# A two-layer attention and expert kernel: the fp32 products of an attention turn in three groups, the other engines' turn reordered, the keys split by GpSimd

### What does this kernel compute?

```python
def _L0_xattn_ref(q, k, v):
    ...
    scale = 1.0 / jnp.sqrt(jnp.float32(D))
    scores = jnp.einsum('bkgsd,bktd->bkgst', qh, kh) * scale
    attn = jax.nn.softmax(scores, axis=-1) / DROPOUT
    out = jnp.einsum('bkgst,bktd->bkgsd', attn, vh)

def _L0_ffn_ref(hidden_states, router_w, gate_w, up_w, down_w):
    ...
    probs = jax.nn.softmax(logits.astype(jnp.float32), axis=-1)
    rw, sel = jax.lax.top_k(probs, TOP_K)
    rw = rw / jnp.sum(rw, axis=-1, keepdims=True)
    def body(acc, expert):
        gw, uw, dw, e = expert
        w_tok = jnp.sum(jnp.where(sel == e, rw, 0.0), axis=-1)
        h = jax.nn.silu(x @ gw.T) * (x @ uw.T)
        y = h @ dw.T
        return (acc + w_tok[:, None] * y, None)
    ...
x = x + _L0_xattn_ref(_layernorm(x, axis=-1), ctx_512, ctx_512)
x = x + _L0_ffn_ref(_layernorm(x, axis=-1), L0_ffn_router_w, L0_ffn_gate_w, L0_ffn_up_w, L0_ffn_down_w)
```

### What was edited?

TensorE's turn is reordered. The fp32 work stood in five places of a turn: the sums' transposes with the sums over values in step 0, the second transposes in step 3 behind the query transposes, the router's transposes in step 4, the second sums in step 5, and the logits in step 6 between two groups of query transposes. It now stands in three: step 0 as it was, the second transposes with the router's transposes in step 2, and the logits with the second sums in step 5. The ranks move from step 1 of the next turn to step 7 of the same one.

For this, the banks are shared in another way: bank 1 takes all query transposes for the maxima, bank 0 all transposes of the sums. VectorE's routing and second norm, and ScalarE's copies, take new steps that fit the order. The first norm is spread over more turns. The high part of the keys and their joining, in turns 0 to 2, move from VectorE to GpSimd, as one multiplication and one addition over 128 x 1024. The first chunk's keys stay on VectorE. The matmuls on the identity that only fill time in the two turns after the last batch (BUSY_AT) go from 15 to 20, and seven of the 16 casts of the down weights are made within these turns instead of four.

```diff
@@ -57,10 +57,16 @@
 DOWN_PARTS = 16
-DOWN_HIGH_AT = {(B, 7): range(0, 3), (B + 1, 2): range(3, 4)}
-BUSY_AT = {(B, 3): 3, (B, 4): 2, (B, 6): 2, (B + 1, 0): 3, (B + 1, 4): 2, (B + 1, 6): 3}
+DOWN_HIGH_AT = {(B, 4): range(0, 3), (B + 1, 4): range(3, 7)}
+BUSY_AT = {(B, 0): 3, (B, 2): 2, (B, 5): 4, (B, 7): 5, (B + 1, 2): 2, (B + 1, 5): 4}
 TABLE_FIRST = 13
-NORMS_AT = {0: 2, UNROLL - 1: 3}
+STATS, AGGRS, NEWTON = ("stats0", "stats1", "stats2", "stats3"), ("aggr0", "aggr1", "aggr2", "aggr3"), ("sq", "corr", "rstd", "shift")
+NORMS_AT = {}
+for turn, chunk in ((-1, 1), (0, 2), (1, 3)):
+    NORMS_AT.update({(turn, u): [(chunk, STATS[u])] for u in range(4)})
+    NORMS_AT[turn, 4] = [(chunk, name) for name in AGGRS]
+    NORMS_AT[turn, 5] = [(chunk, "ve")]
+    NORMS_AT[turn, 7] = [(chunk, name) for name in NEWTON]
 RESULTS_FROM = FIRST_PAGES + RING + TOP_K
...
@@ -242,7 +248,8 @@
         ps = stack.enter_context(nc.psum_tensor("ps", [P, 8, 512], F32))
-        qt_ps = [ps[:, n, :] for n in (0, 1)]
+        qexp_ps = [ps[:, n, :] for n in (0, 1)]
+        qmax_ps, back_ps = ps[:, 1, :], ps[:, 0, :]
         max_ps = [ps[:, n, :] for n in (2, 3)]
...
@@ -502,26 +509,36 @@
         def _(pe):
-            def transpose_q(b, q, done):
+            def transpose_q(b, q, to, done):
                 for g in range(G):
                     src = qrow[:, b.slot, q, g, :, :, :].rearrange("p j n d -> p (j n d)")
-                    last = nc.tensor.transpose(qt_ps[q][:, g * S:(g + 1) * S].bitcast(F32R), src, identr[:, :])
+                    last = nc.tensor.transpose(to[:, g * S:(g + 1) * S].bitcast(F32R), src, identr[:, :])
                 last.then_inc(done, 1)
             def queries_for_max(b, q):
-                pe.wait_ge(query_p.sem, query_p.at("blank", b))
-                if live(b.plus(-3)):
-                    pe.wait_ge(divide_v.sem, divide_v.at(f"att{q}", b.plus(-3)))
-                transpose_q(b, q, qmax_t)
+                if q == 0:
+                    pe.wait_ge(query_p.sem, query_p.at("blank", b))
+                if q:
+                    pe.wait_ge(qmax_copied, b.times(NQ, q))
+                elif live(b.plus(-2)):
+                    pe.wait_ge(qexp_copied, b.times(NQ, -NQ))
+                elif live(b.plus(-1)):
+                    pe.wait_ge(qmax_copied, b.times(NQ))
+                transpose_q(b, q, qmax_ps, qmax_t)
             def queries_for_exp(b, q):
                 pe.wait_ge(max_taken, b.times(KVH, G * (q + 1)))
-                if live(b.plus(1)):
-                    pe.wait_ge(qmax_copied, b.times(NQ, NQ + q + 1))
-                else:
-                    pe.wait_ge(divide_v.sem, divide_v.at(f"att{q}", b.plus(-2)))
-                transpose_q(b, q, qexp_t)
+                if q:
+                    if live(b.plus(1)):
+                        pe.wait_ge(qmax_copied, b.times(NQ, 2 * NQ))
+                    else:
+                        pe.wait_ge(qexp_copied, b.times(NQ))
+                elif live(b.plus(-2)):
+                    pe.wait_ge(divide_v.sem, divide_v.at("att1", b.plus(-2)))
+                elif live(b.plus(-1)):
+                    pe.wait_ge(qexp_copied, b.times(NQ, 1 - NQ))
+                transpose_q(b, q, qexp_ps[q], qexp_t)
             def scores_for_max(b, u):
...
@@ -560,10 +577,14 @@
                 pe.wait_ge(sums_copied, b.times(NQ, q + 1))
-                if live(b.plus(1)):
-                    pe.wait_ge(qexp_copied, b.times(NQ, NQ + q + 1))
+                if q:
+                    pe.wait_ge(divide_v.sem, divide_v.at("att0", b))
+                elif live(b.plus(1)):
+                    pe.wait_ge(qexp_copied, b.times(NQ, NQ + 1))
+                else:
+                    pe.wait_ge(divide_v.sem, divide_v.at("att1", b.plus(-1)))
                 for g in range(G):
-                    last = nc.tensor.transpose(qt_ps[q][:, g * S:(g + 1) * S], otrans[:, q, g * S:(g + 1) * S], ident)
+                    last = nc.tensor.transpose(back_ps[:, g * S:(g + 1) * S], otrans[:, q, g * S:(g + 1) * S], ident)
                 last.then_inc(sums_back, 1)
...
@@ -608,22 +629,23 @@
                         do(queries_for_exp, b, 1)
-                        do(route_rank, b.plus(-3))
+                    if u == 2:
+                        do(transpose_sums, b.plus(-1), 1)
+                        do(route_transpose, b.plus(-2))
                     if u == 3:
                         do(queries_for_max, b.plus(2), 0)
-                        do(transpose_sums, b.plus(-1), 1)
-                    if u == 4:
-                        do(route_transpose, b.plus(-2))
                     if u == 5:
+                        do(route_logits, b.plus(-2))
                         do(sum_values, b, 0)
                         do(queries_for_exp, b.plus(1), 0)
-                        do(route_logits, b.plus(-2))
+                    if u == 7:
+                        do(route_rank, b.plus(-2))
                         do(queries_for_max, b.plus(2), 1)
                     if (b.k, u) in BUSY_AT:
-                        if (b.k, u) == (B, 3):
+                        if (b.k, u) == (B, 0):
                             pe.wait_ge(max_taken, KVH * B)
...
@@ -901,44 +913,36 @@
                 for u in range(KVH):
-                    if u == 7:
+                    if u == 6:
                         do(choose, b2, "top")
                     do(take_max, b.plus(1), u)
-                    if b.k in NORMS_AT:
-                        norm1_piece(NORMS_AT[b.k], u)
-                    if 0 <= b.k < B // UNROLL - 1 and u == 1:
-                        high_keys(b.k + 1)
-                    if 0 <= b.k < B // UNROLL - 1 and u == 6:
-                        join_parts(b.k + 1)
-                    if b.k == -1 and u >= UNROLL:
-                        norm1(1, norm1_v.names[u - KVH])
+                    for c, name in NORMS_AT.get((b.k, u), ()):
+                        norm1(c, name)
                     if u == 0:
-                        do(norm2, b2, "sq")
-                    if u == 1:
-                        do(norm2, b2, "corr")
-                        do(reciprocals, b1, 0)
-                        do(norm2, b2, "rstd")
-                        do(divide, b1, 0)
-                        do(norm2, b2, "shift")
                         do(places, b3, "at")
-                    if u == 2:
                         do(places, b3, "pos")
                         do(count, b3)
-                    if u == 4:
+                    if u == 1:
+                        do(reciprocals, b1, 0)
+                        do(divide, b1, 0)
+                    if u == 3:
                         do(reciprocals, b1, 1)
                             add_attention(dve, nc.vector, b1)
+                    if u == 5:
+                        do(norm2, b1, "stats")
                     if u == 6:
-                        do(norm2, b1, "stats")
                         do(norm2, b1, "aggr")
+                        do(choose, b2, "idx")
                         do(norm2, b1, "ve")
-                    if u == 7:
-                        do(choose, b2, "idx")
                         do(choose, b2, "hot")
                         do(keep_top, b2)
-
-            high_keys(0)
+                    if u == 7:
+                        for name in ("sq", "corr", "rstd", "shift"):
+                            do(norm2, b1, name)
+
+            high_keys()
             for name in norm1_v.names[:-4]:
...
@@ -1179,18 +1181,19 @@
                     if u == 0:
+                        do(normalise2, b.plus(-2))
                         do(copy_sums, b.plus(-1), 1)
-                        do(normalise, b.plus(3))
                     if u == 1:
                         do(copy_qexp, b, 1)
+                        do(keep_counts, b.plus(-3))
                     if u == 2:
-                        do(keep_counts, b.plus(-3))
-                        do(normalise2, b.plus(-2))
+                        do(normalise, b.plus(3))
                     if u == 3:
+                        do(copy_xnt, b.plus(-2))
                         do(copy_qmax, b.plus(2), 0)
+                    if u == 4:
                         do(high_part, b.plus(3))
                     if u == 5:
-                        do(copy_xnt, b.plus(-2))
                         do(copy_sums, b, 0)
...
@@ -1259,6 +1262,18 @@
                                             ALU.mult, ALU.add).then_inc(done, 1)
+
+            def high_keys(c):
+
+                pool.wait_ge(k_in[c], 16)
+                pool.wait_ge(krows_v.sem, krows_v.at("rows", Idx(0, c - 1)))
+                nc.gpsimd.tensor_scalar(khigh[:, :], chunk_keys(c), cst[:, C_SPLIT:C_SPLIT + 1], None, ALU.mult).then_inc(krows_v.sem, 1)
+
+            def join_parts(c):
+
+                raw = chunk_keys(c)
+                pool.wait_ge(krows_v.sem, krows_v.at("low", Idx(0, c)))
```

(50 more changed lines are left out.)

### What did one profiled run look like?

One profiled execution on the slowest core, in us unless ns is written; L12 is line 12 of the kernel. 1 busy time (PEld: TensorE's weight loads), 2 busy tenths in 40 slices (PEclk: granted clock), 3 DMA queues, 4 the chain that ended last, 5 costly groups with the idle time before them and its releaser, 6 DMA issues.

```text
span 357.0 us, 10170 instructions
## 1 busy us (share of the span) xinstructions
PE 318.1 (89%) x2157; PEld 241.2 (68%) x2158; DVE 279.7 (78%) x1104; ACT 259.1 (73%) x705; POOL 213.7 (60%) x270
## 2 busy tenths in 40 slices
PE   0888988999999999999979979999999989989950
PEld 0654555566665666666545779999998978979940
DVE  7899999888888888888565677777657885877774
ACT  1458888798999999998856457777776765767840
POOL 1433323667766666665677137777776674776770
PEclk9999999999999999999995999999999998999995
DMA  7869811222676897611222546556677797677744
GB/s 245 209 174 316 285 31 45 79 91 88 204 204 207 241 315 228 207 50 61 78 77 108 146 137 186 182 183 194 208 223 223 257 283 249 207 234 217 215 130 139
DMA packets 45895, 63.84 MB, mean 179 GB/s; under 512 B 9619, under 2 KB 36382, under 8 KB 45856
## 3 DMA queue, kind: packets, MB, share of 16 engines
q1 hardware_dynamic: 37936, 46.07, 44.8%
q0 software_dynamic: 7632, 17.07, 13.0%
q10 hardware_dynamic: 288, 0.26, 0.2%
HBM read 37.93 MB, written 27.53 MB: 183 GB/s over the span
## 4 chain that ended last, share of the span: by engine, by line
PE 59%; DVE 12%; issue 11%; POOL 7%; DMA 7%; ACT 1%; POOLq 1%; DVEq 0%; SPq 0%; ACTq 0%
PE ps L672 13%; PE ps L534 9%; PE ps L557 7%; PE ps L544 6%; PE ps L666 5%; PE ps L509 4%; POOL slots L1294 4%; DVE qrow L788 4%; DMA results<-probs,dest 3%; PE ps L693 3%; PE ps L566 3%; PE ps L690 3%; PE ps L678 2%; PE ps L691 2%; DMA x<-x_in_dram 2%
## 5 line engine op out<-in xcount | busy, mean ns | idle before, releaser
L1346 POOL DMA_INDIRECT results<-probs,dest x95 | 100.2, 1055 | 49.3 <-issue 25.2
L788 DVE TENSOR_REDUCE qrow<-ps 128x4 fp32r<-128x512 f32 x128 | 86.1, 684 | 9.4 <-PE ps L534 8.6
L1294 POOL DMA_INDIRECT slots<-slotrow,pos x64 | 64.6, 1009 | 40.4 <-issue 23.7
L1142 ACT ACTIVATE probs<-ps 128x512 f32<-128x512 f32 x128 | 75.2, 601 | 7.0 <-PE ps L544 6.3
L672 PE MATMUL ps<-guw,probs 128*128 (+1 forms) x380 | 78.6, 330 | 0.0
L534 PE MATMUL ps<-scoring 128*128 128x512 f32 x128 | 59.7, 466 | 4.7 <-DVE qrow L788 3.6
L672 PEld LDWEIGHTS ps<-guw,probs 128*128 128x128 f32 x380 | 60.1, 192 | 0.2 <-ACT probs L1231 0.2
L544 PE MATMUL ps<-scoring 128*128 128x512 f32 x128 | 51.2, 402 | 0.0
L534 PEld LDWEIGHTS ps<-scoring 128*128 128x128 f32 x128 | 23.9, 187 | 38.5 <-DVE qrow L788 25.8
L1058 DVE TENSOR_TENSOR probs<-probs,ps 128x96 f32<-128x96 f32 x95 | 24.0, 253 | 31.0 <-ACT probs L1215 27.1
L1221 ACT COPY probs<-ps 128x256 f32<-128x256 f32 x95 | 35.3, 372 | 13.4 <-PE ps L693 7.9
(11 more groups left out here) (125 smaller groups left out, 623.1 us busy)
## 6 DMA issues: line engine op xcount, KB each, us to landing
krows<-slots SPq DMA_DIRECT2D x95, 132.0 KB
qrow<-results SPq DMA_DIRECT2D x15, 512.0 KB
guw<-gate_up SPq DMA_DIRECT2D x16, 384.0 KB
slots<-cst SPq DMA_DIRECT2D x4, 1056.0 KB, 10.3
dw<-down SPq DMA_DIRECT2D x8, 384.0 KB
krows<-ctx_k SPq DMA_DIRECT2D x4, 512.0 KB, 4.9
x<-x_in_dram SPq DMA_DIRECT2D x4, 512.0 KB, 5.9
xn<-x_by_group SPq DMA_DIRECT2D x16, 128.0 KB, 2.1
```

Source lines behind the costliest of these rows:

```text
L788: nc.vector.reduce_max(qrow[:, b.slot, q, g, :, 3, 0], max_ps[u % 2].rearrange("p (j t) -> p j t", t=S), AX).then_inc(max_taken, 1)
L1142: nc.scalar.activation(probs[:, h, :], exp_ps[h % 2], ACT.Exp, scale=SCALE).then_inc(exp_taken, 1)
L1294: nc.gpsimd.indirect_dma_start(slots, bass.IndirectOffsetOnAxis(pos[:, b.slot, k:k + 1], 0), slotrow[:, b.slot, :], None).then_inc(scatter ...
L1346: nc.gpsimd.indirect_dma_start(results, bass.IndirectOffsetOnAxis(dest[:, t.slot:t.slot + 1], 0), yout[:, t.slot, :], None, bounds_check=N ...
```

### How long did it take before?

| | |
|---|---|
| time, median of 3 runs | 357.05 us (356.07 to 357.33) |
| profiled execution, its own time | 358.88 us, span 357.0 us |
| busy: TensorE, VectorE, ScalarE, GpSimd | 318.1, 279.7, 259.1, 213.7 us |
| chain that ended last, by engine | TensorE 59%, VectorE 12%, issue 11%, GpSimd 7%, DMA 7% |
| L534, scores for the maxima | 128 products, mean 466 ns |
| L788, the maxima | 128 reductions, 86.1 us, mean 684 ns |
| L1142, the exponentials | 128, 75.2 us, mean 601 ns |
| L557, sums over the values (fp32) | 256 matmuls, 33.5 us busy |

### What was predicted before the run?

TensorE was taken to bound the steady attention turns, VectorE those with keys. Fp32 groups (about 3.2 us) and keys (1.6 us) sum to 4.8 us: 357.05 - 4.8 = 352.2 us, range 347.0 to 357.5 us.

### Did it help?

The kernel now needs 3.4% more time.

The changed kernel takes 369.86 us (369.03 to 371.45, 4 runs) against 357.19 us (356.07 to 360.37) of the kernel before: a ratio of 1.0345, with a 95% interval of 1.027 to 1.042. It is slower by 12.7 us, and the prediction said 352.2 us.

What follows compares the result with a forecast made beforehand.

Steps and rivals of the forecast that it cites:

- TensorE is the limit, so that fewer fp32 places shorten the turn: Steady attention turns: TensorE, busy 19.96 of 20 us, bounds the 9.68 us turn; joining five fp32 places to three shortens it.
- the three groups of fp32 work are worth 0.25 us a turn net, 0.5 us gross: TensorE's attention turns: 0.25 us per fp32 place removed, less half for new waits; about 3.2 us over 13 turns.
- VectorE has room: Steady attention turns: unstated assumption; the prediction gave VectorE as busy 17.61 of 20 us, below TensorE's 19.96.
- the ranks' wait is the strongest way to the slower side: Ranks in step 7 behind VectorE's choice: TensorE waits some 0.5 us every turn, about 359 us; slower given 0.14.
- the keys on GpSimd give 1.6 us: Three turns with keys, limited by VectorE at 10.21 us against 9.68: keys on GpSimd save 0.5 us each, 1.6 in all.
- the filling at the stage's end counts as nothing: End of the attention stage: the changed filling was counted as no gain or loss.
- the expert stage stays as it is: Expert stage, after attention: no change in its time was expected.

### Why was the prediction wrong?

**The main cause.** A gain of 4.8 us was forecast, and the kernel lost 12.7 us. The new order put the choice of the experts right ahead of the ranks, and the division and the second norm right ahead of the transposes of step 2, so that TensorE waits for VectorE twice in each turn of the attention stage, and it laid VectorE's second norm beside GpSimd's low part of the queries, which stretched it. TensorE's idle time went from 0.2 to 8.5 us in 80 us, and the turn from 9.53 to 10.82 us. With only the order eased (GpSimd makes the low part half a turn earlier, TensorE the ranks one step later, VectorE the first division ahead of a maximum instead of behind it) and all fp32 groups and shared banks kept, the kernel took 355.12 us against 369.86, and its turn 9.50 us. So neither the groups nor the banks are slow in themselves; 14.7 us hang on the order of three pieces.

**That TensorE is the limit, so that fewer fp32 places shorten the turn.** Right of the kernel before: no engine's handoff ended a wait of TensorE for more than 0.2 us in 80. The step that failed was to keep this limit for the changed order. Of 0.25 us for each of the two places removed, the prediction set half aside for new waits, 0.25 us a turn; measured were 1.15 us of TensorE idle a turn (8.54 us in 80, times 10.82), and the turn became 1.3 us longer instead of 0.25 us shorter.

**That the three groups of fp32 work are worth 0.25 us a turn net, 0.5 us gross.** Oversized. In the kernel with the order eased, where no wait of TensorE's products was left, the turn was 9.50 us against 9.53. By that the two places fewer are worth less than 0.1 us a turn. The 0.11 us behind such a place, read from the trace, is real (0.34 us against 0.23 to the next product, before and after), but it was doubled for an entry that no row showed, and part of it was taken up again elsewhere: the router's transposes, for one, take 0.41 us of the chain of waits in the eased kernel (from 125.57 us) and 0.22 us in the kernel before (from 128.57 us).

**That VectorE has room.** Not put in words, and an omission that counted. The prediction counted VectorE's instructions at the length they had. Three of them, 0.15 us or less each before, took 0.43, 0.66 and 0.50 us on the mean between 80 and 160 us (1.2 us more a turn), because they met GpSimd's low part. With the low part alone moved away from them they took 0.16 us each, and the kernel 366.26 us, 3.6 us less. The ranks, moved as well, then took off a further 6.6 us, and the division ahead of the maximum 4.6 us more. A sign of this stood in the kernel before: the choice of the experts at 124.00 us overlapped the low part (0.72 us from 123.59) and took 0.46 us, and in the changed kernel, away from it, 0.32 us. That was not isolated. The Trainium skill, "SBUF — State Buffer", section "Who interferes with whom", says that a VectorE instruction with two inputs in SBUF contends with a GpSimd instruction that reads SBUF, and calls the pair of ports that the two share an exclusive lock. The trace agrees for an instruction that starts within the low part: the norm's have two such inputs, and the one of 0.72 us from 120.63 lasts until the low part is over. The one ahead of it, 0.77 us from 119.83, lies before the low part's recorded start at 120.58 and ends with that start; the rule alone doesn't explain it.

**That the ranks' wait is the strongest way to the slower side, with 0.5 us a turn and 359 us.** The place was right, and the size of its row (0.43 us a turn on TensorE's matmuls, 3.0 us in seven turns), but not its share. The room of 1.7 us that the prediction gave the choice before was counted from its start; from its end (124.46) to the ranks (125.73) it was 1.3 us. With the ranks alone back in the next turn the kernel stayed at 370.59 us, since the waits for the division (5.8 to 8.3 us in 80) and for the maxima (none to 1.1 us) grew by what was saved. It was worth 6.6 us only after the stretched norm was short. A price for one wait isn't a price for the loss when a second wait stands behind it.

**That the keys on GpSimd give 1.6 us.** In the kernel before with that part alone they gave 0.2 us or nothing (ratio 0.9995, 0.9959 to 1.0032). The 0.5 us a turn came from one of two distances: the joinings of the kernel before stand at 31.92, 40.46 and 50.67 us, so one of these turns took 10.21 us and the other 8.54. VectorE was relieved, and the second batch's logits came 2.8 us earlier. But GpSimd's first scatter started at 59.02 us against 59.65, with the last seed of the first norm queued behind it, and VectorE waited 2.8 us for that seed. GpSimd's work on the keys (2.85, 1.20 and 2.38 us a turn) was over by 48.3 us and isn't what made it late; what holds the scatter stays open. The change also makes that seed two turns earlier, ahead of the scatter (at 41.35 us in the changed kernel), and in the kernel with the order eased the fourth batch's second normalisation started at 75.63 us against 79.17 before. So what the eased kernel gains on the kernel before lies for the most part in the first turns: by then it was 3.5 us ahead, the nine turns behind gave 0.7 us more, and the last three took 3.0 us back. How much of it is the keys' was not tested.

**That the filling at the stage's end counts as nothing.** The last three batches took 3.6 us more than before, and 3.0 us of that were still there in the kernel with the order eased (23.34 against 20.36 us). That was not isolated. The chain of waits there runs over GpSimd's scatters in both kernels, and which of the moved pieces lengthens it stays open.

**That the expert stage stays as it is.** Right as far as the runs can tell: from its first product on, the profiled executions took 153.4 us against 154.7, and 153.0 us in the kernel before with only the keys moved.

### What carries over to other kernels?

When a program's turn is reordered, draw for each handoff between engines when it is made and when it is needed in the new order; busy shares of the old order don't tell. Waits in series hide one another. An experiment that takes one away and changes nothing doesn't acquit it, so test them together, in the order in which the chain of waits names them. Compare an instruction's mean length before and after too, for the same instruction can cost four times as much beside another engine's work.

### What did the runs show of the hardware?

- VectorE instructions on 128x1 elements with two inputs in SBUF took up to 0.79 us beside or just ahead of a GpSimd subtraction of 128x256, and 0.16 us away from it. GpSimd's scatter alone did not do this: in the kernel with the low part moved all three ran in 0.16 us within a scatter (130.11 to 131.16 us). A scatter with the low part queued right behind it did, shortly ahead of the low part: 0.77 us from 119.83 (low part from 120.58) and 0.61 us from 87.45 (from 88.04), where the instruction at 87.26 still took 0.16 us. Whether the queued instruction holds VectorE up before its own start wasn't tried.
- Not every overlap did this: the choice of the experts (128x128, two inputs in SBUF) took 0.32 us at 118.55 beside GpSimd's seed on 128x1 (0.57 us from 118.54).
- GpSimd's one-operation multiplication of 128x1024 with an fp32r output took 2.86 us, and the two-operation one in place in fp32 1.19 us:

```profile
24.19 2.86 POOL L1270 TENSOR_SCALAR guw<-krows,cst 128x1024 fp32r<-128x1024 f32 x1
27.15 1.19 POOL L1263 TENSOR_SCALAR krows<-krows,cst 128x1024 f32<-128x1024 f32 x1
```

What makes the difference, the output's type, the tile or the form of the operation, was not separated.
